# A four-layer decoder on one core: the second mixture of experts on dispatched slots in place of all tokens

**Profiler page.** The page is one execution under the profiler, slowest core; times in us unless marked ns, Lnnn a source line. Parts: engine busy times, 40 slices in busy tenths (PEclk is TensorE's granted clock), DMA queues, the critical chain, the costliest instruction groups (busy, mean ns, idle before and its releaser), DMA issues. The chain is left out here.

```text
span 709.1 us, 13984 instructions
## 1 busy us (share of the span) xinstructions
PE 574.9 (81%) x5667; PEld 436.1 (62%) x5668; DVE 491.7 (69%) x1124; ACT 305.6 (43%) x550; POOL 123.2 (17%) x90
## 2 busy tenths in 40 slices
PE   4977895347998978777999979996987789989644
PEld 1545464236887855545888968775874558856522
DVE  5687677676658478675864473879468597559785
ACT  2655343214335534524333344462344453537346
POOL 3001103101223210131312231111121023410000
PEclk9999999567999999978999999998999899999855
DMA  8120000000232130100122213541004320000000
GB/s 334 60 92 2 1 3 1 1 0 0 67 93 65 45 120 2 46 0 2 45 90 90 89 45 103 151 123 41 1 14 99 69 60 3 2 1 2 2 1 31
DMA packets 17302, 35.40 MB, mean 50 GB/s; under 512 B 1747, under 2 KB 12118, under 8 KB 16982
## 3 DMA queue, kind: packets, MB, share of 16 engines
q1 hardware_dynamic: 17238, 34.50, 16.1%
HBM read 25.58 MB, written 0.52 MB: 37 GB/s over the span
## 5 line engine op out<-in xcount | busy, mean ns | idle before, releaser
L595 PE MATMUL score<-parts 128*128 128x512 f32 x576 | 159.7, 415 | 4.1 <-DVE parts L1235 1.9
L1251 DVE TENSOR_TENSOR pw<-score,pT 128x512 f32<-128x512 f32 x96 | 65.7, 689 | 83.3 <-ACT pT L1483 83.1
L1483 ACT ACTIVATE pT<-score 128x512 f32<-128x512 f32 x96 | 57.1, 597 | 151.5 <-PE score L595 151.5
L595 PEld LDWEIGHTS score<-parts 128*128 128x128 f32 x576 | 104.6, 195 | 24.0 <-DVE parts L1235 2.2
L595 PEld LDWEIGHTS ptb<-moe,pw 128*128 128x128 f32 x768 | 99.1, 193 | 8.4 <-issue 2.9
L595 PE MATMUL ptb<-moe,pw 128*128 128x128 f32 x768 | 101.1, 277 | 0.0
L1575 POOL TENSOR_TENSOR parts<-moe,parts 128x512 fp32r<-128x512 f32 (+1 forms) x32 | 59.1, 1848 | 167.8 <-ACT parts L1471 167.8
L1545 POOL TENSOR_TENSOR rstd<-ve,mhalf 128x4 f32<-128x4 f32 x28 | 28.8, 1027 | 269.1 <-DVE ve L1048 269.0
L1417 ACT ACTIVATE pw<-pw 128x1024 f32<-128x1024 f32 x40 | 42.3, 1057 | 66.5 <-DVE pw L984 66.4
L601 PE MATMUL unit<-sA,y 128*128 128x128 f32 x96 | 20.2, 350 | 50.3 <-DVE y L1054 33.8
L1411 ACT ACTIVATE pT<-ptb 128x512 f32<-128x512 f32 x80 | 43.7, 593 | 38.8 <-PE ptb L753 38.6
(11 more groups left out here) (212 smaller groups left out, 868.6 us busy)
## 6 DMA issues: line engine op xcount, KB each, us to landing
moe<-in_w SPq DMA_DIRECT2D x16, 768.0 KB, 4.4
vb<-km SPq DMA_DIRECT2D x64, 128.0 KB, 2.4
moe<-in_w SPq DMA_DIRECT2D x16, 384.0 KB, 3.3
moe<-in_w3qkv SPq DMA_DIRECT2D x1, 1536.0 KB, 6.4
sB<-in_packB SPq DMA_DIRECT2D x1, 1024.5 KB, 9.8
sA<-in_packA SPq DMA_DIRECT2D x1, 899.5 KB, 5.5
km<-in_wf SPq DMA_DIRECT2D x1, 768.0 KB, 5.6
x<-in_x SPq DMA_DIRECT2D x2, 256.0 KB, 4.4
```

What stands on the lines that cost most here:

```text
L595: return nc.tensor.matmul(o, l, r, start=first, stop=last, **kw)
L1251: v.tensor_tensor(pr[:, k % 4, :], score[k % 2][:, 512:1024], sg[:, k % 2, :], ALU.mult)\
L1483: a_.activation(sg[:, k % 2, :], score[k % 2][:, 0:512], ACT.Silu).then_inc(silued, 1)
```

**Timings so far.**

| | us |
|---|---|
| median of 3 runs | 710.93 (705.92 to 712.14) |
| the profiled execution | 710.89 |
| its span in the trace | 709.1 |
| PE busy | 574.9 (81%) |
| DVE busy | 491.7 (69%) |
| ACT busy | 305.6 (43%) |
| POOL busy | 123.2 (17%) |

**Reference program.**

```python
def _L2_ffn_ref(x, ln_gamma, ln_beta, Wr, W12, W3):
    ...                                   # T = 1024, E = 8, K = 2, D_FF = 512, CF = 1.25
    xn = (xf - mu) / jnp.sqrt(var + 1e-05) * ln_gamma + ln_beta
    logits = jnp.clip(xn @ Wr.T, -CLAMP, CLAMP)
    ...                                   # probs = softmax(logits)
    top_p, top_i = jax.lax.top_k(probs, K)
    ...                                   # the (token, expert) pairs, sorted by expert
    rank = jnp.arange(Sslots, dtype=counts.dtype) - offsets[e_s]
    cap = max(1, math.ceil(math.ceil(T * K * CF) / E))          # 320
    kept = rank < cap
    pos = jnp.where(kept, rank, cap)
    buf = jnp.zeros((E, cap, D), x.dtype).at[e_s, pos].set(xn[t_s], mode='drop')
    gu = jnp.einsum('ecd,efd->ecf', buf, W12)
    g, u = (gu[..., :D_FF], gu[..., D_FF:])
    h = jax.nn.silu(g) * u
    y = jnp.einsum('ecf,edf->ecd', h, W3)
    y_slot = y[e_s, jnp.minimum(pos, cap - 1)] * (w_s * kept.astype(x.dtype))[:, None]
    out = jnp.zeros((T, D), x.dtype).at[t_s].add(y_slot)
...
x = x + _L2_attn_ref(_layernorm(x, axis=-1), ...)
x = x + _L2_xattn_ref(_layernorm(x, axis=-1), ctx_1024, ...)
x = x + _L2_ffn_ref(_layernorm(x, axis=-1), ...)
x = x + _L3_attn_ref(_layernorm(x, axis=-1), ...)   # rotary, 16 heads of 64
x = x + _L3_xattn_ref(...)
x = x + _L3_ffn_ref(...)
```

**Modification.** The second experts work on 320 slots for each expert, in 32 steps in all, and no longer on the two halves of all tokens. For this, the rank of each (token, expert) pair is turned into a row number; GpSimd writes the normed rows with sixteen indirect DMAs of 128 rows (eight for each half) to a buffer in device memory, which is zeroed early in the kernel; SyncE loads the 320 rows of an expert, TensorE transposes them in three blocks, ScalarE applies the norm's scale and shift, and the high and low parts are made for each expert. The products of a step have 320 columns, and the down products come in blocks of 128, 128 and 64 rows. ScalarE copies an expert's result out, SyncE stores it to a second buffer, and after the last expert GpSimd fetches two rows for each token with sixteen indirect DMAs (eight for each half), which VectorE weights and adds to x. The small cross-attention of half 1, its norms and gates now lie wholly ahead of the experts, the norm and L3's input of half 0 wholly behind them, and the chain of L3's attention has seven empty places ahead of its first pair. Other places are shifted by a few steps.

```diff
-CUT1, CUT2 = 15, 8
+CUT1, LEAD3 = 15, 7
...
-    "small L2, half 1 begins": [12, 13, 14, 15, 16, 17, 18, 19],
-    "M2 gates, half 0": [2, 4, 5],
-    "small L2, half 1 goes on": [3, 4, 5, 6, 9, 9],
-    "L3 constants": [4, 8, 10, 10, 13, 13],
-    "M2 gates, half 1": [1, 2, 3],
-    "A3 norm, half 0": [3, 4, 5, 6],
-    "A3 input, quarter 0": [8, 8, 9, 10, 10, 10, 11, 14, 14, 14, 14, 15, 15, 15],
-    "A3 input, quarter 1": [17, 17, 18, 18, 19, 19, 19, 19, 19, 19, 19, 19, 20, 20],
-    "A3 norm, half 1": [0, 0, 0, 1],
-    "key mask": [2],
-    "A3 input, quarter 2": [1, 1, 1, 2, 2, 2, 2, 2, 3, 3, 3, 3, 3, 3],
-    "A3 input, quarter 3": [3, 3, 3, 3, 4, 4, 4, 5, 5, 5, 5, 5, 5, 5],
-    "X3 clear values 0": [7],
-    "A3 output, X3 input, half 0": [9, 9, 10, 10, 10, 10],
-    "X3 clear values 1": [6],
-    "A3 output, X3 input, half 1": [12, 12, 13, 13, 14, 15],
-    "last norm, half 0": [18, 19, 20, 21, 22],
-    "last gates 0": [22],
-    "last norm, half 1": [22, 22],
-    "last pair 2": [23],
-    "last pair 3": [24],
-    "last pair 4": [26],
-    "last sums": [30],
+    "small L0 L1, half 1 goes on": [3, 5, 6, 11, 12, 13, 14, 14],
+    "padding mask": [9],
+    "M1 gates, half 1": [1],
+    "A2 input, half 0": [3, 4, 5, 7, 8, 10, 12, 12],
+    "A2 input, half 1": [0, 0, 1, 2, 3, 4, 4, 7],
+    "small L2, half 0": [8, 8, 9, 11, 12, 13, 14, 15, 17, 17, 18, 19, 19],
+    "M2 first splits": [19, 19, 23],
+    "small L2, half 1": [12, 13, 14, 16, 17, 18, 19, 20, 20, 21, 22, 23, 24],
+    "M2 gates, half 0": [19, 20, 22],
+    "M2 first rows": [9],
+    "L3 constants": [8, 9, 11, 15, 17, 18],
+    "L3 weights": [6],
+    "M2 gates, half 1": [30, 32, 36],
+    "M2 return, half 0": [0, 2],
+    "M2 return, half 1": [5, 5],
+    "A3 norm, half 0": [2, 2, 3, 4],
+    "A3 input, quarter 0": [3, 3, 3, 4, 4, 4, 4, 5, 5, 5, 6, 6, 6, 6],
+    "A3 input, quarter 1": [5, 5, 5, 6, 6, 6, 6, 7, 7, 7, 7, 8, 8, 8],
...
+    def slotted_experts(fills):
+
+        n, per, end = 0, NF[2], E * NF[2]
+        while n <= end + 1 or n <= max(fills, default=0):
+            e = n // per
+            if n < end:
+                out.append(("GU", 2, 0, n))
+                if n % per == 0 and 0 < e < E - 1:
+                    out.append(("split", 2, e + 1))
+                if n % per == 1 and e < E - 1:
+                    out.append(("slots", e + 1))
+                if n % per == 2 and e < E - 2:
+                    out.append(("rows", e + 2))
+            out.extend(fills.get(n, []))
+            if 2 <= n <= end + 1:
+                out.append(("DN", 2, 0, n - 2))
+                if (n - 1) % per == 0:
+                    out.append(("rows_out", (n - 2) // per))
+                    if (n - 2) // per + SLOTS < E:
+                        out.append(("load", 2, (n - 2) // per + SLOTS))
             n += 1
 
     def project(a, c):
...
     place(fills, "A2 input, half 1", ln(6, 1, False) + ln(7, 1) + project(A2, 1))
     place(fills, "small L2, half 0", small2(0))
     place(fills, "M2 first splits", [[("split", 2, 0)], [], [("split", 2, 1)]])
-    place(fills, "small L2, half 1 begins", small2(1)[:CUT2])
+    place(fills, "small L2, half 1", small2(1))
+    for c in range(2):
+        place(fills, f"M2 gates, half {c}", [[("gate", 2, c)], [("rank", c)], [("scatter", c)]])
+    place(fills, "L3 weights", [[("load3", 0)]])
     attend([(A2, p) for p in range(HP)] + [None] + [(A2, p) for p in range(HP, PAIRS)], fills)
+    out.extend([("rows", 0), ("rows", 1), ("slots", 0)])
     fills = {}
-    place(fills, "M2 gates, half 0", [[("gate", 2, 0)], [], [("rank", 0)]])
-    place(fills, "small L2, half 1 goes on", small2(1)[CUT2:])
+    place(fills, "M2 first rows", [[("load3", 1)]])
     place(fills, "L3 constants", [[("bvo",)], [("abs3",)], [("wsum",)], [("ternary", 0)], [("ternary", 1)], [("ternary", 2)]])
-    experts(2, 0, fills)
+    slotted_experts(fills)
+
     fills = {}
-    place(fills, "M2 gates, half 1", [[("gate", 2, 1)], [], [("rank", 1)]])
+    for c in range(2):
+        place(fills, f"M2 return, half {c}", [[("gather", c)], [("add2", c)]])
     place(fills, "A3 norm, half 0", ln(11, 0) + [[("bias", 11, 0)]])
     for G in range(2):
         place(fills, f"A3 input, quarter {G}", queries3(G))
-    experts(2, 1, fills)
-
-    fills = {}
...
-    attend([(A3, p) for p in range(PAIRS)] + [None] * 3 + [(X3, p) for p in range(PAIRS)], fills)
+    attend([None] * LEAD3 + [(A3, p) for p in range(PAIRS)] + [None] * 3 + [(X3, p) for p in range(PAIRS)], fills)
...
+        slots_in = nc.dram_tensor("slots_in", (E * CAP, D), F32).ap()
+        slots_out = nc.dram_tensor("slots_out", (E * CAP, D), F32).ap()
+        token_rows = oT[:, 0:2 * 3 * D].rearrange("p (s b d) -> p s b d", s=2, b=3)
+        out_rows = qs[:, 0:2 * 3 * D].rearrange("p (s b d) -> p s b d", s=2, b=3)
+        slotT = yT[:, 0:2 * CAP].rearrange("p (s n) -> p s n", s=2)
+        slot_hi = parts[:, 0:2 * CAP].rearrange("p (s n) -> p s n", s=2)
+        slot_lo = parts[:, T:T + 2 * CAP].rearrange("p (s n) -> p s n", s=2)
+        back = parts[:, 2 * T:4 * T].bitcast(F32).rearrange("p (t d) -> p t d", d=D)
+        zero_row = parts[:, 0:D].bitcast(F32)
+        slot_at = sb("slot_at", [P, 2, 2, TILES], U32)
+        r8 = sb("r8", [P, 4, 2, TILES])
...
-                    if n == 0:
-                        pe.wait_ge(y_low, nth("ysplit", m_, c) + 1)
+                    if m_ == 1:
+                        yh, yl, w = yhi[:, half(c)], ylo[:, half(c)], HALF
+                        if n == 0:
+                            pe.wait_ge(y_low, nth("ysplit", m_, c) + 1)
+                    else:
+                        yh, yl, w = slot_hi[:, e % 2, :], slot_lo[:, e % 2, :], CAP
+                        if f == 0:
+                            pe.wait_ge(y_low, 2 + e + 1)
                     if f == 0:
                         pe.wait_ge(w_low, nth("split", m_, E * c + e) + 1)
                     slot = (E * c + e) % 2
                     pe.wait_ge(*holder[k % 2])
                     holder[k % 2] = (hidden, k + 1)
                     for h in range(2):
-                        o = score[k % 2][:, 512 * h:512 * h + 512]
+                        o = score[k % 2][:, 512 * h:512 * h + w]
                         sl = slice(h * fn + f * P, h * fn + (f + 1) * P)
-                        mm(o, wlo[m_][:, slot, sl], yhi[:, half(c)], True, False)
-                        mm(o, whi[m_][:, slot, sl], yhi[:, half(c)], False, False)
-                        m = mm(o, whi[m_][:, slot, sl], ylo[:, half(c)], False, True)
+                        mm(o, wlo[m_][:, slot, sl], yh, True, False)
+                        mm(o, whi[m_][:, slot, sl], yh, False, False)
+                        m = mm(o, whi[m_][:, slot, sl], yl, False, True)
                     m.then_inc(gu_full, 1)
                 elif kind == "DN":
                     m_, c, n = args
@@ -872,10 +927,18 @@
                     pe.wait_ge(hidden, k + 1)
                     tb = tbank(("m", m_, c, e))
 
-                    for i in range(HT):
-                        m = mm(tb[:, i * P:(i + 1) * P], pr[:, k % 4, i * P:(i + 1) * P], wdn[m_][:, (E * c + e) % SLOTS, f, :],
-                               f == 0 and i == 0, f == NF[m_] - 1 and i == HT - 1, skip_group_check=True)
+                    blocks = [(i * P, P) for i in range(HT)] if m_ == 1 else BLOCKS
+                    for i, (o, r) in enumerate(blocks):
+                        m = mm(tb[0:r, o:o + P], pr[:, k % 4, o:o + r], wdn[m_][:, (E * c + e) % SLOTS, f, :],
+                               f == 0 and i == 0, f == NF[m_] - 1 and i == len(blocks) - 1, skip_group_check=True)
                     m.then_inc(downed, 1)
+                elif kind == "slots":
+                    e, = args
+                    u = new(("slots", e))
+                    pe.wait_ge(ld_rows[e % 2], 32 * (e // 2 + 1))
+                    for i, (o, r) in enumerate(BLOCKS):
+                        m = nc.tensor.transpose(u[:, o:o + r], token_rows[0:r, e % 2, i, :], A("ident", r)[:, 0:r])
+                    m.then_inc(unit_full, 1)
...
                 elif kind == "rank":
 
                     c, = args
-                    key = ("rank", c)
-                    gf = gw[:, HT * c:HT * (c + 1), :].rearrange("p t e -> p (t e)")
+                    key, sl = ("rank", c), slice(HT * c, HT * (c + 1))
+                    first = spread(m8[:, HT * c, 0:1], [[1, 2], [E, HT]])
+                    expert = spread(f8[:, HT * c, 0:1], [[1, 2], [E, HT]])
                     full(dve, key)
-                    done(v.scalar_tensor_tensor(gf, bank(key)[:, 0:HT * E], float(CAP), gf, ALU.is_lt, ALU.mult), key)
+                    for k in range(2):
+                        last = v.tensor_tensor(e8[:, k, sl, :], bank(key)[:, 0:HT * E].rearrange("p (t e) -> p t e", e=E),
+                                               e8[:, k, sl, :], ALU.mult)
+                    done(last, key)
```

(203 more changed lines are left out.)

2 lines of the change are left out of this document (removed), and 5 rows, old and new, of the table PLACES.

**Forecast.** It took TensorE to set the pace in the second expert stage of about 190 us; afterwards 38 + 60 + 25 + 22 + 15 = 160 us would stand there, saving 30 us, 711 to 681 us, range 652 to 706.

**After the run.** Faster: a run takes 3.5% less time than it did.

The kernel after took 685.68 us (median of 5 runs, 683.4 to 688.16) against 710.93 us before; the ratio is 0.9649 with a 95% interval of 0.9616 to 0.9681, some 25 us saved.

The account below looks back on a forecast made before the run.

Parts of the forecast that it names:

- serial stretches: From the second half's norms to L3's first scores, plus the second quarter: 38 + 60 + 25 + 22 + 15 = 160 us, replacing 190.
- The dispatch ahead of the experts: Before the experts: norms, gate and rank about 20 us, eight indirect writes with landing 13, row load and transpose 5; 38 us.
- The experts' stage: Second experts after the change: 32 steps of about 1.55 us, 50 us, and 60 us with row transposes and edges.
- the down products: In each expert step: four 128-column products before, three down products after; 128 columns advance every 0.133 us.
- the six products: In each expert step: six products, 512 columns at 0.275 us each before, 320 columns at 0.19 us after.
- The return: Behind the experts: store 3 us, eight gathers and landing 13, sum, norm and turn 9; together 25 us.
- L3's first quarter: Before any L3 score: four rotations on VectorE, some 16 us, with projection and swap 22 us.
- L3's second quarter: Within L3's attention: input work formerly hidden now costs about 15 us more.
- The way to the other side: Indirect transfers of 128 rows occupy GpSimd 3.5 us and more; sixteen exposed add 35 us, 716 us; slower by over 1%: 0.10.

**Why the prediction was right in its total and wrong in some of its terms.**

The prediction said 681 us, by 160 us of serial stretches in place of a stage of 190 us. The kernel took 685.68 us against 710.93. The way was right and the closeness of the total was luck in part: the experts came out 10 us longer than predicted and the first quarter of L3's input 15 us longer, the second quarter 9 us shorter, and the parts ahead, which were not in the sum, gave 7 us. The main cause of the gain is the one that the prediction named: dispatching cut the experts' products from 64 steps of 512 columns to 32 of 320, which shortened the experts from 190.7 to 69.8 us, and the work that had been woven between them then ran by itself, 36.9 + 22.7 + 37.5 = 97 us of it. From the second half's finished x to L3's first scores that is 166.8 us in place of 191.1 (327.3 to 518.4), so 24 us gained; the parts ahead gave 6.7 us more, and from the first scores to the end 5.8 us were lost again (196.5 in place of 190.7), together the 25 us of the two traces (709.1 and 683.9 us).

- **The dispatch ahead of the experts: right.** 38 us were predicted, 36.9 measured: 20.5 us to the first write of the second half (20 predicted), 11.1 for the writes (13) and 5.3 for loading and turning the rows (5). The estimate of 1.3 us for an indirect write of 128 rows met 1.28 us, but by luck: it was taken from a small GpSimd operation of 1.0 us, and no row gave the 0.3 us on top. The landing took 2.2 us.
- **The experts' stage: sized too short.** 60 us were predicted, 50 of them for the steps; 69.8 were measured. The term that failed is the down products. Three for a step were priced at 0.40 us together; in the trace they take 0.90 us, and a step 1.88 us in place of 1.55, so 32 steps make the missing 10 us. Their count was wrong, since each is two matmul instructions, eight for a step before and six after, and their price was wrong too, since 0.133 us is a busy time over count and records of full blocks start 0.111 us apart. So was that of the six products, 0.98 us for 1.14 predicted, though 0.197 us of busy time for each fits the predicted 0.19. In the step before the two errors cancelled: 2.2 us predicted, 2.27 measured, so that the reading of 140 us of products in a stage of 190 was nearly right (64 steps of 2.27 are 145). After the change they didn't cancel, as the last block of each expert has 64 rows and not 128: its two records and the start of what follows took 0.57 us in each step where two records of a full block took 0.22, 10.9 us in all.
- **The return: right.** 25 us predicted, 22.7 measured.
- **L3's first quarter: sized too short.** 22 us were predicted, 37.5 measured. Until the first rotation 10.9 us passed, with projection and swap, in which VectorE waited (a swap is four transfers, issued 0.6 us apart, that land some 2.4 us later); then 23.7 us until the last rotation that the first scores need, of which rotation is 14.6 us, for 16 predicted; and 2.9 us more until the scores. In the 23.7 us the rest was the second half's sum and norm and two copies of values, which stand in VectorE's order ahead of the last rotation; the prediction had not counted them.
- **L3's second quarter: sized too long.** 15 us were predicted, 5.8 us are left at the end, by the difference of the two traces; VectorE was busy for 10.7 us more behind the first scores (149.7 us in place of 139.0). With the second half's sum and norm moved behind the first quarter's rotation, the first scores came about 6 us sooner after the turned norm and the total stayed at 685.63 us. So the two quarters are one piece of VectorE's work: 37 us predicted together, 43 measured.
- **Moved places: not counted.** The prediction left the early places out. Taken alone into the kernel before they gave 3.4 us (705.61 against 708.99), and with the old places put back into it the kernel after took 690.01 us in place of 685.68, 4.3 us more. How much of the 6.7 us ahead of the dispatch comes from places moved further on was not taken apart.
- **The way to the other side.** The prediction's strongest reason for a slower kernel was an indirect transfer of 3.5 us and more, 35 us more in all. That sixteen of them stand in line was right: with plain transfers in token order, which leave the dispatch out, the kernel took 669.56 us in its one run. But one took GpSimd 1.28 to 1.30 us, and against plain transfers the sixteen cost 16 us.
- **A row misread.** The stage was said to begin with the first Silu just before 330 us. What ScalarE did on the Silu's line from 315 to 330 us was a table load of 1.28 us; the first Silu began at 330.9 us. The length of 190 us holds all the same: the experts' products ran from 328.0 to 518.6 us.

TensorE's clock is a small part of these terms. The experts' first twelve products began at a granted clock of 0.50, its lower level of 1.2 GHz, and took 3.4 us; twelve at 1.00, its upper level of 2.4 GHz, take 2.0. The 48 products of the first quarter's projection began at 0.50 too, were at 1.00 after 4 us, and took 13.9 us; in the kernel before sixteen of the same form took 4.0 us at 1.00. By these rows the clock makes some 3 us, which is an estimate, as no run takes it apart.

What the weaving was worth is bounded by another run. With half of the hidden units of the kernel before left out and everything else woven as before, it took 669.81 us (one run) in place of 708.99: 73 us of products less, by 2.27 us for each of 32 steps, gave 39 us. The stage was 148 us long, and TensorE's longest waits in it were for VectorE. So with the woven work in these places cheaper products alone did not shorten the stage by what they cost; how far better places would go is open.

**What to carry to other kernels.**

When a change removes products from a stage that hides other work, don't price the stage by the products alone: here half of them, 73 us, was worth 39 us with all weaving kept, and a dispatch that ends the weaving left 25 of 121 us. Take a step's length from the start of one step to the start of the next, and count its instructions in the trace: one down product was two records, busy time over count held overlaps, and only together did the two errors give the right step before. Look at the odd block of a new shape by itself, as the 64-row block made the 10 us by which the experts' term was short. After such a change the next limits stand in line and can be read off one by one: sixteen indirect transfers 16 us, and VectorE's rotation, where another order gained nothing.

**What the runs showed of the hardware that was not expected.**

In the experts after the change, TensorE lost time at each change between records of a full tile and records of a half one. Records of a down product with 128 columns of weights start 0.111 us apart; the first with 64 columns starts 0.205 us after the last with 128, and what follows with 128 starts 0.203 us after the last with 64 (medians over 32 steps). The transposes of an expert's last 64 rows show the same, 0.203 us into them and 0.202 us out. It comes to 10.9 us for the down products. No run with a full last block was made, so that the change of form is the cause is read from these rows and not tested.

A VectorE instruction on eight numbers for each partition took 2.60 us, on the path of the dispatch: GpSimd was free at 339.7 us and waited 1.45 us for the row numbers that come of it. Its timeline in the kernel after, and the same instruction with plain transfers, with a step of the norm ahead of it:

```profile
336.78 0.28 DVE L1314 TENSOR_REDUCE r<-e 128x4 f32<-128x32 f32 x2
337.09 2.60 DVE L1316 TENSOR_SCALAR r<-r 128x8 f32<-128x8 f32 x1
339.61 0.16 DVE L1317 SCALAR_TENSOR_TENSOR r<-r,m 128x8 f32<-128x8 f32 x1
```

```profile
327.67 3.12 DVE L1119 TENSOR_SCALAR y<-y,mv,rstd 128x128 f32<-128x128 f32 x4 [1.12 <-POOL rstd L1663]
...
339.72 0.17 DVE L1316 TENSOR_SCALAR r<-r 128x8 f32<-128x8 f32 x1
```

GpSimd ran its subtraction of a weight's high part from 337.28 us for 2.37 us, and VectorE's instruction ended as that ended, at 339.7 us; with plain transfers GpSimd began it at 327.6 us, long before, and the instruction took 0.17 us. There it met VectorE's last step of the norm instead, four instructions that took 3.12 us from 327.67 us on, in place of 1.12. The subtraction had come so late in the kernel after because GpSimd first issued the first half's eight writes. The Trainium skill, on the page "SBUF — State Buffer", section "SBUF: two separate sides", says that GpSimd and some instructions of VectorE share a pair of ports as an exclusive lock, held for a whole instruction while the other waits. The traces agree: 2.60 us beside 2.37, and 3.12 beside 2.34. In the first of the two VectorE's record begins 0.2 us ahead of GpSimd's, which no row explains.

The records of most of the indirect writes last 0.97 us and of the reads 1.00 us, while the rows land 2.2 us and 2.6 us after issue. The Trainium skill, on the page "Perfetto Trace Analysis", section "DMA Instruction — SWDGE (GPSIMD)", says that such a record ends when the descriptors are generated, and not when the data has moved. The trace agrees in that the records end before the rows have landed, by these two pairs of numbers.
